# Gate broadcasts from SP in a ring of three, and a down product four tiles behind, in a mixture-of-experts layer

**Trace summary.** How to read it: one execution, slowest core, us unless ns; L and a number is a source line. 1 busy time by engine, 2 the same in 40 slices (tenths; PEclk the granted TensorE clock), 3 DMA queues, 4 the chain that set the end, 5 groups by cost and what they waited for, 6 DMA issues and landing times.

```text
span 362.0 us, 3742 instructions
## 1 busy us (share of the span) xinstructions
PE 281.6 (78%) x1126; PEld 220.5 (61%) x1126; DVE 234.1 (65%) x373; ACT 170.7 (47%) x268; POOL 127.9 (35%) x82
## 2 busy tenths in 40 slices
PE   0857565766099988767779995199999899999972
PEld 0645344654088766646558884178777688888851
DVE  5899799797287659896873875135653864444444
ACT  3561533670226775635437661244456555444423
POOL 0010120010257625652756463255423354444200
PEclk9998968968589999898989999579999999999998
DMA  6600110011232211221313223253222233324001
GB/s 189 257 0 1 45 37 7 0 43 45 101 126 100 87 43 48 58 69 44 88 45 96 79 54 115 100 155 122 87 88 63 69 93 95 117 87 141 5 0 58
DMA packets 12928, 27.70 MB, mean 77 GB/s; under 512 B 1328, under 2 KB 4016, under 8 KB 12784
## 3 DMA queue, kind: packets, MB, share of 16 engines
q1 hardware_dynamic: 10272, 23.07, 20.7%
q10 hardware_dynamic: 2640, 4.44, 3.5%
HBM read 26.32 MB, written 1.18 MB: 76 GB/s over the span
## 4 chain that ended last, share of the span: by engine, by line
PE 48%; DVE 25%; ACT 8%; issue 7%; ACTq 7%; DMA 3%; SPq 1%; POOL 1%; DVEq 0%; POOLq 0%
PE ps L1068 25%; PE ps L1079 14%; ACTq L358 6%; ACT hh L376 2%; DMA x<-in_xT 2%; PE ps L990 2%; PE ps L1022 2%; DVE hl L788 2%; DVE h L782 2%; DVE slot L728 2%; PE ps L1169 2%; DVE slot L699 1%; PE ps L1029 1%; DVE slot L726 1%; DVE slot L719 1%
## 5 line engine op out<-in xcount | busy, mean ns | idle before, releaser
L209 POOL TENSOR_TENSOR wlo<-raw,whi 128x768 fp32r<-128x768 f32 x48 | 92.9, 1935 | 104.4 <-ACT whi L365 104.3
L1068 PE MATMUL ps<-x2h,whi 128*128 128x512 f32 x192 | 82.0, 427 | 2.8 <-issue 2.8
L376 ACT ACTIVATE hh<-h 128x512 fp32r<-128x512 f32 x48 | 30.2, 629 | 105.8 <-DVE h L782 78.6
L1068 PE MATMUL ps<-x2l,whi 128*128 128x512 f32 x192 | 78.7, 410 | 0.0
L788 DVE TENSOR_TENSOR hl<-h,hh 128x512 fp32r<-128x512 f32 x48 | 35.5, 740 | 57.9 <-ACT hh L376 57.9
L1079 PE MATMUL ps<-hh,whi 128*128 128x512 f32 x96 | 40.1, 418 | 33.0 <-DVE hl L788 33.0
L224 POOL TENSOR_TENSOR sg<-sg,gates 128x512 f32<-128x512 f32 x24 | 34.2, 1425 | 84.0 <-ACT sg L371 68.8
L1068 PE MATMUL ps<-x2h,wlo 128*128 128x512 f32 x192 | 61.8, 403 | 0.3 <-POOL wlo L209 0.3
L782 DVE TENSOR_TENSOR h<-ps,sg 128x512 f32<-128x512 f32 x48 | 32.9, 686 | 42.3 <-PE ps L1068 34.5
L365 ACT ACTIVATE whi<-raw 128x768 fp32r<-128x768 f32 x48 | 40.4, 841 | 20.0 <-PE ps L1079 18.2
L1068 PEld LDWEIGHTS ps<-x2h,whi 128*128 128x128 f32 x192 | 38.1, 198 | 12.4 <-issue 3.4
(11 more groups left out here) (122 smaller groups left out, 337.3 us busy)
## 6 DMA issues: line engine op xcount, KB each, us to landing
raw<-in_experts SPq DMA_DIRECT2D x48, 384.0 KB, 3.0
gates<-gate_rows ACTq DMA_DIRECT2D x16, 256.0 KB
x<-in_xT SPq DMA_DIRECT2D x4, 256.0 KB, 6.5
ctx<-in_ctxT SPq DMA_DIRECT2D x1, 1024.0 KB, 9.8
wp<-in_wproj SPq DMA_DIRECT2D x1, 768.0 KB, 8.0
out<-dx SPq DMA_DIRECT2D x1, 512.0 KB, 3.9
out<-dx SPq DMA_DIRECT2D x2, 256.0 KB, 2.4
wp<-in_wproj SPq DMA_DIRECT2D x1, 256.0 KB, 6.6
```

Source lines behind the costliest of these rows:

```text
L209: nc.gpsimd.tensor_tensor(wlo[i % SLOTS][:, :], raw[i % 2][:, :], whi[i % SLOTS][:, :].bitcast(f32), ALU.subtract).then_inc(s["w_lo"], 1)
L376: nc.scalar.activation(hh[i][:, :], h[i][:, :], ACT.Copy).then_inc(s["hh"], 1)
L1068: last = mm(ps[:, 4 + 2 * i + which, :], part[w_][:, a:a + P], x_[:, k, hf * HT:(hf + 1) * HT], start=(m == 0), stop=(m == len(parts) - 1))
```

**Timings so far.**

| | before |
|---|---|
| median of 3 runs | 362.94 us |
| profiled execution, its own time | 363.83 us |
| span of the profile | 362.0 us |
| TensorE (PE) busy | 281.6 us (78%) |
| VectorE (DVE) busy | 234.1 us (65%) |
| ScalarE (ACT) busy | 170.7 us (47%) |
| GpSimd (POOL) busy | 127.9 us (35%) |
| chain that ended last, by engine | PE 48%, DVE 25%, ACT 8%, issue 7%, ACTq 7%, DMA 3% |
| `gates<-gate_rows` | 16 DMAs of 256 KB, issued by ScalarE's queue |
| `raw<-in_experts` | 48 DMAs of 384 KB, issued by SP, 3.0 us to landing |

**Reference program.**

```python
logits = x @ router_w.T
probs = softmax(logits)
rw, sel = top_k(probs, 8)
rw = rw / sum(rw)
for e, wg, wu, wd in experts:            # 32 experts
    w_e = sum(where(sel == e, rw, 0))
    h = silu(x @ wg) * (x @ wu)
    acc = acc + h @ wd * w_e[:, None]
x = layernorm(x + acc)
```

**Patch.** The expert tiles are put in group order: the three parts of one group follow one another, so that one gate broadcast serves three tiles in a row. The broadcasts are issued by SP, between the refills of the raw weights, into a ring of three buffers. `h` is formed as u times silu, without waiting for the gate, and weighed afterwards in place. The down product follows four tiles behind instead of two; there are eight slots of split weights instead of four, and four `h` buffers. `whi` is made three tiles ahead instead of two. All loops over the second half are unrolled. The work on the first half's output comes some tiles later, as its last down product does.

```diff
-SLOTS = 4
+PARTS = INNER // IG
+SLOTS = 8
+RAWS, GATES_KEPT, H_KEPT, HALVED = 2, 3, 4, 2
+LAG, AHEAD, EARLY = 4, 3, 4
...
+        def wait_weighed(eng, n):
+            eng.wait_ge(s["weighed" if n < TILES else "weighed_b"], n % TILES + 1)
...
+            def refill(w):
+                sp.wait_ge(s["w_hi"], w - RAWS + 1)
+                sp.wait_ge(s["w_lo"], w - RAWS + 1)
+                sp.dma_start(raw[w % RAWS][:, :], experts[w % TILES]).then_inc(s_raw[w % RAWS], 16)
+
+            def load_gates(q):
+                hf, gr = q // GROUPS, q % GROUPS
+                if gr < GATES_KEPT:
+                    sp.wait_ge(s_rows, 16 * (hf + 1))
+                if q >= GATES_KEPT:
+                    wait_weighed(sp, PARTS * (q - GATES_KEPT + 1) - 1)
+                sp.dma_start(gates[:, q % GATES_KEPT, :],
+                             gate_rows[hf, EG * gr:EG * (gr + 1), :].unsqueeze(1).to_broadcast([EG, IG, HT])
+                             ).then_inc(s_gates[q % GATES_KEPT], 16)
+
+            for w in range(RAWS, STEPS_ALL):
+                refill(w)
+                if w == EARLY:
+                    for q in range(GATES_KEPT):
+                        load_gates(q)
+                if w % PARTS == PARTS - 1 and w // PARTS >= GATES_KEPT:
+                    load_gates(w // PARTS)
...
             def weigh(n):
-                i = n % 2
-                if n < GROUPS:
-                    pool.wait_ge(s_gates[n], 16)
-                pool.wait_ge(s["silu"], n + 1)
-                nc.gpsimd.tensor_tensor(sg[i][:, :], sg[i][:, :], gates[:, 0, n % GROUPS, :],
-                                        ALU.mult).then_inc(s["sw"], 1)
+                q, kept = n // PARTS, h[n % H_KEPT]
+                pool.wait_ge(s_gates[q % GATES_KEPT], 16 * (q // GATES_KEPT + 1))
+                pool.wait_ge(s["h"], n + 1)
+                nc.gpsimd.tensor_tensor(kept[:, :], kept[:, :], gates[:, q % GATES_KEPT, :],
+                                        ALU.mult).then_inc(s["weighed"], 1)
...
             def router_out(hf):
...
                 act.dma_start(gate_rows[hf], gateT[:, :]).then_inc(s_rows, 16)
-                act.wait_ge(s_rows, 16 * (hf + 1))
-                for gr in range(GROUPS):
-                    act.dma_start(gates[:, hf, gr, :],
-                                  gate_rows[hf, EG * gr:EG * (gr + 1), :].unsqueeze(1).to_broadcast(
-                                      [EG, IG, HT])).then_inc(s_gates[gr], 16)
...
-            def step(n, j, raws, ahead=True, beside=None):
-                silu(n, j % 2)
-                if ahead:
-                    upper_w(n + 2, j + 2, raws)
+            def step(n, beside=None):
+                if n >= LAG - 1:
+                    upper_h(n - LAG + 1)
+                silu(n)
+                if n == 0:
+                    upper_w(EARLY)
+                if EARLY < n + AHEAD < STEPS_ALL:
+                    upper_w(n + AHEAD)
                 if beside:
                     beside(n)
-                upper_h(n, j % 2)
...
-            def step(n, i):
-                hidden(n, i)
-                rest_h(n, i)
+            def step(n):
+                if n >= LAG - 1:
+                    rest_h(n - LAG + 1)
+                hidden(n)
+                if n >= TILES:
+                    weigh(n)
...
-            def step(n, j, hf):
-                up(0, n, j, hf)
-                down(n - 2, j - 2, hf)
-                up(1, n, j, hf)
+            def step(n):
+                up(0, n)
+                if n >= LAG:
+                    down(n - LAG)
+                up(1, n)
```

More of the change, by code:

```diff
@@ L109, in build @@
         gate_rows = nc.dram_tensor("gate_rows", [HALVES, EXPERTS, HT], f32, kind="Internal").ap()
-        gates = sb("gates", [P, HALVES, GROUPS, HT])
-        raw = [sb(f"raw{i}", [P, 3 * DIM]) for i in range(2)]
+        gates = sb("gates", [P, GATES_KEPT, HT])
+        raw = [sb(f"raw{i}", [P, 3 * DIM]) for i in range(RAWS)]
         whi = [sb(f"whi{i}", [P, 3 * DIM], f32r) for i in range(SLOTS)]
@@ L116, in build @@
         sg = [sb(f"sg{i}", [P, HT]) for i in range(2)]
-        h = [sb(f"h{i}", [P, HT]) for i in range(2)]
-        hh = [sb(f"hh{i}", [P, HT], f32r) for i in range(2)]
-        hl = [sb(f"hl{i}", [P, HT], f32r) for i in range(2)]
+        h = [sb(f"h{i}", [P, HT]) for i in range(H_KEPT)]
+        hh = [sb(f"hh{i}", [P, HT], f32r) for i in range(HALVED)]
+        hl = [sb(f"hl{i}", [P, HT], f32r) for i in range(HALVED)]
         z3 = dx[:, :, :, :].rearrange("p c b s -> p c (b s)")
@@ L151, in build @@
             logits top shifted ex zsum rz probs best marked chosen csum rcs gate gateT_ps gateT
-            w_hi w_lo g u silu sw h hh hl down out z3 mean3 cen3 sq3 var3 lnv3 r03 r0sq3 vr3 rn3
+            w_hi w_lo g u silu h weighed weighed_b hh hl down out z3 mean3 cen3 sq3 var3 lnv3 r03 r0sq3 vr3 rn3
             y3 sums""".split()
@@ L157, in build @@
             for n in "z mean cen sq var lnv r0 r0sq vr rn".split())
-        s_raw = [sem(f"raw{i}_in") for i in range(2)]
+        s_raw = [sem(f"raw{i}_in") for i in range(RAWS)]
         s_rows = sem("gate_rows_out")
-        s_gates = [sem(f"gates_in{g}") for g in range(GROUPS)]
+        s_gates = [sem(f"gates_in{i}") for i in range(GATES_KEPT)]
         def need(eng, sm, n):
@@ L180, in _ @@
             sp.dma_start(ctx[:, :, :, :], ctxT).then_inc(s_ctx, 16)
-            for w in range(2):
+            for w in range(RAWS):
                 sp.dma_start(raw[w][:, :], experts[w]).then_inc(s_raw[w], 16)
[L184 to L194, removed]
+            def refill(w):
[18 more added lines that the diff above has]
+                    load_gates(w // PARTS)
             for k, (a, b) in enumerate(parts3):
@@ L206, in _, with rest_w @@
                     nc.gpsimd.memset(t_[:, :, 0:1], 0.0).then_inc(s["pads"], 1)
-            def rest_w(w, i):
+            def rest_w(w):
                 pool.wait_ge(s["w_hi"], w + 1)
-                nc.gpsimd.tensor_tensor(wlo[i % SLOTS][:, :], raw[i % 2][:, :],
-                                        whi[i % SLOTS][:, :].bitcast(f32),
+                nc.gpsimd.tensor_tensor(wlo[w % SLOTS][:, :], raw[w % RAWS][:, :],
+                                        whi[w % SLOTS][:, :].bitcast(f32),
                                         ALU.subtract).then_inc(s["w_lo"], 1)
@@ L219, in weigh @@
             def weigh(n):
-                i = n % 2
-                if n < GROUPS:
-                    pool.wait_ge(s_gates[n], 16)
-                pool.wait_ge(s["silu"], n + 1)
-                nc.gpsimd.tensor_tensor(sg[i][:, :], sg[i][:, :], gates[:, 0, n % GROUPS, :],
-                                        ALU.mult).then_inc(s["sw"], 1)
-            weigh1(0)
[L229 to L245, removed]
+                q, kept = n // PARTS, h[n % H_KEPT]
[3 more added lines that the diff above has]
+                                        ALU.mult).then_inc(s["weighed"], 1)
+            weigh1(0)
+            for w in range(EARLY + 1):
+                rest_w(w)
+            for n in range(STEPS_ALL):
+                if EARLY < n + AHEAD < STEPS_ALL:
+                    rest_w(n + AHEAD)
+                if n < TILES:
+                    weigh(n)
         @block.scalar
@@ L349, in router_out @@
                 if hf:
-                    for g in range(GROUPS):
-                        act.wait_ge(s_gates[g], 16)
+                    act.wait_ge(s_rows, 16)
                 nc.scalar.activation(gateT[:, :], ps[0:EXPERTS, 2, :],
@@ L355, in router_out, with upper_w, silu, upper_h @@
                 act.dma_start(gate_rows[hf], gateT[:, :]).then_inc(s_rows, 16)
-                act.wait_ge(s_rows, 16 * (hf + 1))
-                for gr in range(GROUPS):
-                    act.dma_start(gates[:, hf, gr, :],
-                                  gate_rows[hf, EG * gr:EG * (gr + 1), :].unsqueeze(1).to_broadcast(
-                                      [EG, IG, HT])).then_inc(s_gates[gr], 16)
-            def upper_w(w, i, raws):
-                act.wait_ge(s_raw[i % 2], 16 * raws)
+            def upper_w(w):
+                act.wait_ge(s_raw[w % RAWS], 16 * (w // RAWS + 1))
                 need(act, s["down"], w - SLOTS + 1)
-                nc.scalar.activation(whi[i % SLOTS][:, :], raw[i % 2][:, :], ACT.Copy).then_inc(s["w_hi"], 1)
-            def silu(n, i):
+                nc.scalar.activation(whi[w % SLOTS][:, :], raw[w % RAWS][:, :], ACT.Copy).then_inc(s["w_hi"], 1)
+            def silu(n):
+                i = n % 2
                 act.wait_ge(s["g"], n + 1)
-                if not isinstance(n, int) or n >= 2:
-                    act.wait_ge(s["h"], n - 1)
+                need(act, s["h"], n - 1)
                 nc.scalar.activation(sg[i][:, :], ps[:, 4 + 2 * i, :], ACT.Silu).then_inc(s["silu"], 1)
[L373 to L376, removed]
+            def upper_h(n):
+                i = n % HALVED
+                wait_weighed(act, n)
```

(114 more changed lines are left out.)

**After the run.** Change in run time: -4.3%.

The changed kernel takes 348.09 us (median of 4 runs, 346.36 to 348.60) against 362.94 us, a ratio of 0.9573 (95% interval 0.9530 to 0.9615). In a second comparison it came to 0.9591 (0.9547 to 0.9634). It is faster by 15 us; 29 us were forecast, and the time lies above the range. Of the kernel without weighing in the first half, further down, the profiled execution at 342.24 us was a slow one and is left out of the ratio.

The account below looks back on a forecast made before the run. It took TensorE as the bound where nothing holds it up, and its waits as the time to win: 8 + 11.4 + 3 + 2.5 + 4 = 28.9 us off 362.9 us, so 334 us, range 322 to 347 us.

Parts of the forecast that it names:

- The direction: Whole kernel: the change makes it faster, chance 0.92; no difference 0.02, slower 0.06.
- First stop: First half: ScalarE's row of gate broadcasts holds TensorE from 89.84 to 98.94 us; 8 us of 9.1 us counted as won.
- VectorE's stretch: From 140 to 180 us: TensorE idle 9.08 us, limited by VectorE's in-order work on the other units; 4 us counted as won.
- broadcasts in front of refills: Way to slower: each of 16 broadcasts delays a raw-buffer refill 2.5 us, 40 us given back, 374 us; chance of slower 0.06.
- Second stop: ScalarE's second row of eight gate broadcasts makes the down product wait for its `hl`; all 11.4 us counted as won.
- Slow matmuls: Around the second row of broadcasts the granted clock averages 0.83 against 1.00 later; about 3 us won, an estimate.
- Later waits for `hl`: After 225 us: the other waits for `hl`, 2.5 us, should be covered by the longer lag of the down product.

**Why the prediction was wrong in size and right in direction.**

**What made the kernel faster** is that ScalarE no longer issues the second half's eight gate broadcasts in a row, 11.8 us in all, in front of the `hh` that TensorE's next down product needs. With these eight moved to SP alone the kernel before took 0.9726 of its time (0.9635 to 0.9817) against 0.9573 (0.9530 to 0.9615) for the whole change. TensorE's wait of 11.4 us there fell to 1.5 us, its busy time fell by 2.8 us for the same matmuls, and the profile was 12.8 us shorter, of the change's 15.4 us. The direction and this mechanism were predicted.

**Why it was not more: in the first half VectorE is the bound, not TensorE.** The prediction began with TensorE as the bound wherever nothing holds it, and added up its stops as if each could be taken out by itself. For the first half it counted 12 us: 8 us for the stop behind the first eight broadcasts, and 4 us where TensorE was idle from 140 to 180 us. This is the step that failed: TensorE's idle time there fell by 1.0 us. Its waits for `hl`, the rest part of `h` that VectorE makes, between 84 and 222 us, before and after (total, times, longest):

```profile
PE ps L1079 <- DVE hl L788: 19.1, 5, 11.6
...
PE ps L1080 <- DVE hl L789: 19.4, 8, 5.3
```

The long stop got shorter and the others took its place. From 130 to 178.5 us of the changed kernel VectorE is busy for 47.50 of 48.50 us: it finishes the two recurrent blocks for the other half of the tokens and does `h` and `hl` between those long steps, in order. With `hl` left out of the first half (24 instructions, TensorE's work unchanged) the kernel took 0.9275 (0.9203 to 0.9347) of the time before, 334.6 us, and TensorE's idle time from the first tile to the twenty-first was 13.2 us instead of 24.4 us. The prediction had named VectorE's in-order work from 140 to 180 us itself, and counted 4 us there all the same.

By steps, 28.9 us predicted and 15.4 us measured in the spans of the profiles. TensorE's time is busy time and idle time, so the rows of three stages tell where the difference lies: from the start of the first tile's silu to that of the twenty-first, to the twenty-fifth (around the change of halves), and to the last. Before (window, length, TensorE busy; the granted clock is the third number from the end):

```profile
80.14:211.78 131.64, 106.19 (x429) 82.99 (x428) 91.31 (x116) 65.78 (x98) 66.56 (x39) 0.90 0.23 71
211.78:241.34 29.56, 18.11 (x69) 14.14 (x68) 13.25 (x27) 8.61 (x14) 13.12 (x8) 0.77 0.36 111
241.34:343.40 102.06, 100.53 (x425) 79.50 (x424) 52.88 (x74) 51.06 (x74) 41.03 (x22) 1.00 0.29 91
```

After:

```profile
81.66:203.76 122.10, 97.68 (x404) 76.76 (x405) 95.19 (x114) 64.45 (x97) 67.97 (x39) 0.96 0.26 82
203.76:224.04 20.28, 18.25 (x74) 14.24 (x73) 13.77 (x28) 8.68 (x14) 13.65 (x9) 0.92 0.28 83
224.04:324.72 100.68, 100.52 (x425) 79.46 (x424) 52.26 (x73) 48.80 (x74) 40.62 (x22) 1.00 0.31 101
```

- *First stop and VectorE's stretch, 8 + 4 = 12 us counted.* TensorE's idle time fell from 25.45 us to 24.42 us, by 1.03 us: 0.9 us up to the ninth tile and 0.1 us behind it. The first stop was in part turned into another: SP puts the refill of raw weights behind three broadcasts, it lands after 11.2 us, and ScalarE, which waits for it in order, holds back `hh`. With two refills issued ahead of the broadcasts the kernel took 345.5 us against 348.6 us on the same chip, 3.1 us less. The prediction had named broadcasts in front of refills as the way to a slower kernel, 40 us for all 16; it happened with one group of three.
- *Second stop, 11.4 us counted.* Idle time fell from 11.45 us to 2.03 us, by 9.42 us. The 2.0 us that are left are a wait for an `hl` that VectorE starts at 207.93 us, behind its router steps.
- *Slow matmuls, 3 us counted.* TensorE's busy time for the same 1126 matmuls fell from 281.65 us to 277.42 us, by 4.23 us, at a mean granted clock of 0.916 and 0.945; in a second profile of the changed kernel it was 279.6 us. Around the change of halves nothing of this was gained by the whole change: 18.11 us before and 18.25 us after, against 16.35 us with the eight broadcasts alone on SP, where the granted clock was 1.00. Behind the wait of 2.0 us it fell to the lower of its two levels, 0.50 (1.2 GHz):

```profile
208.00:210.00 2.00, 1.23 (x5) 1.04 (x6) 2.00 (x5) 0.10 (x1) 0.64 (x1) 0.92 0.66 205
210.00:212.00 2.00, 2.00 (x7) 1.52 (x6) 2.00 (x2) 0.00 (x0) 2.00 (x2) 0.50 0.00 0
212.00:214.00 2.00, 2.00 (x10) 1.50 (x9) 2.00 (x2) 0.19 (x1) 1.18 (x1) 0.72 0.00 0
214.00:216.00 2.00, 2.00 (x11) 1.60 (x10) 0.81 (x2) 1.55 (x4) 1.30 (x1) 1.00 0.76 219
```

- *Later waits for `hl`, 2.5 us counted.* From the twenty-fifth tile's silu to the last, idle time fell from 1.53 us to 0.16 us, by 1.37 us.
- *Start and end, nothing counted.* Idle time rose by 0.38 us ahead of the first silu and by 0.27 us behind the last. The first silu came 1.5 us later (81.7 against 80.1 us), and between 81.7 and 84.2 us in the profiles of the changed kernel and its variants; where this comes from was not traced. The last silu is followed by 21.9 us instead of 18.6 us, because four down products of 1.39 us are owed behind the last u product instead of two. That is work put off and not work added, so it is no loss by itself. The chain of waits of the changed kernel, at its end:

```profile
326.07 1.40 PE ps L1069 x6
327.47 1.40 PE ps L1080 x6
329.01 0.70 DVE hl L789
329.84 1.64 PE ps L1080 x6
...
333.07 1.64 PE ps L1080 x6
334.73 0.70 DVE dx L945
```

The sum is 1.03 + 9.42 + 4.23 + 1.37 - 0.38 - 0.27 = 15.40 us. Of the 13.5 us that are missing, 11.0 us are missing in the first half. What the lag of four tiles is worth by itself was not run.

**GpSimd's work makes VectorE slower.** The weighing moved from `sg` before `h` to `h` after it, and VectorE's busy time rose from 234.1 us to 240.8 us over the same 373 instructions; the mean of all 48 `hl` rose from 740 to 906 ns. An `hl` that takes 0.69 us by itself took 2.30 us from 131.87 us on, ending 0.54 us after GpSimd's subtraction `wlo` did (131.64 + 1.99 = 133.63 us). The `h` product, with one input from PSUM, was never longer than 0.69 us. With the weighing of the first half left out, the kernel took 0.9362 (0.9282 to 0.9442) and VectorE's busy time fell by 15.8 us. The kernel before weighs on GpSimd as well, so 6.7 us of VectorE's busy time is what came with the change; some of the gain in time may be the shorter way from `h` to `hh`. The Trainium skill says in "SBUF — State Buffer", section "Who interferes with whom", that a VectorE instruction with two SBUF inputs contends with a GpSimd instruction that reads SBUF, and that one with at most one SBUF input, outside VectorE's 2-port modes, does not; the trace agrees, with 2.30 us for the first kind and at most 0.69 us for the second.

**What to carry to other kernels.**

Before adding up the stops of the engine that looks like the bound, look at the busy share of the others in the same stretch. Here VectorE was busy for 33.68 of 40 us before and for 47.50 of 48.50 us in the stretch of the first half that it fills now, and of 12 us counted there 1.0 us came. Measure a gain by what the bound engine waits and works, and not by how far another engine has come: at the ninth tile ScalarE was 8.7 us faster, and TensorE had waited 0.9 us less. When a row of DMA issues moves to another queue, see which load then stands behind it and who waits for that load in order.

**What the runs showed of the hardware.**

The gate broadcasts are slow in the queue and not only in the issue. ScalarE's first five issues of the first half took 0.52 to 1.10 us, and from the sixth on 2.5 us each; the prediction had taken 2.5 us for all eight, and the row took 11.9 us. A broadcast of 256 KB in 2.5 us is 105 GB/s, and from 89 to 97 us the DMA engines moved 102 GB/s on the mean, so the late issues went at the pace of the transfers. SP's three took 1.87 us together, and the load behind them paid, 11.2 us instead of 3.0 us. Around the eight, from 84 to 99 us of the kernel before, the DMA engines' share (second number from the end) was

```profile
84.00:99.00 15.00, 3.40 (x16) 2.44 (x14) 5.77 (x11) 1.57 (x3) 1.57 (x2) 0.68 0.23 85
```

0.23 of 16 engines, about four of them, at 85 GB/s on the mean. The Trainium skill explains in "DMA: Bandwidth & Descriptors", section "Why a DMA increments its semaphore by 16 and not by 1", that a transfer is split over as many engines as the largest number up to 16 that divides the slowest dimension of both its access patterns; the source here begins with 4 experts, and the share agrees with four engines. A broadcast written with a longer outer dimension was not tried.
